# Audio tower on one core: the token-layout load as one 128-row transfer, block rows in clip order, softmax weights placed by DMA

## The chip, the core and the metric

The kernel runs on one core of a Trainium2 chip. The time is device microseconds of that core for one whole execution. The kernel before took 938.38 us as the median of three runs (934.58 to 943.59).

## The reference, cut to what matters

Input `x` is 64 clips of 750 rows of 256 float32 numbers. Each clip is cut into blocks of 16 rows (47 blocks, the last one padded), and each block becomes one token:

```
w     = softmax over the 16 rows of (rows @ w_proj_w + b)
wmean = sum_k w[k] * row[k]
wvar  = sum_k w[k] * (row[k] - wmean)^2 ;  wstd = sqrt(wvar + 1e-8)
bmax  = max over the 16 rows
token = LN(concat(wmean, wstd, bmax) @ s_proj_w + s_proj_b) * ln_g + ln_b + pos_emb[block]
h     = token + attention(LN(token))      # a linear state carried from token to token
out   = h + experts(LN(h))                # 8 experts, two chosen for each token
```

All of it is float32.

## The kernel before, in words

A tile is two consecutive blocks of all 64 clips, so 128 tokens; there are 24 tiles. The kernel reads `x` twice for each tile, in two layouts:

- **`xt` (token layout)**: partition = token, 16 rows x 256 numbers in a line (16 KB a partition, 2 MB a tile). VectorE makes the logits from it (`dots`, L993) and the maxima (L1002 and after).
- **`xx` (block layout)**: partition = a group of 4 rows of one clip (`q`) and one of 32 clips (`b`), 4 slots beside each other (4 KB each, 2 MB a tile). ScalarE squares it (L556) and TensorE sums it with the softmax weights (L752).

The weights of the sums are the softmax exponents `expo` (128 tokens x 16). They must come from the token layout into the block layout (`weight`, 128 x 16). Sixteen small ScalarE copies do this (`place_weights`, L568); GpSimd then spreads them over a mask into `spread` (L445), TensorE sums.

The work is a software pipeline, written by hand: in window k, tile k is loaded, tile k-1 gets logits and squares, tile k-2 its sums, k-3 its projection, k-4 and k-5 the attention, k-6 the experts' shared part and the store. Each engine has a fixed order of steps within a window (`period`), and semaphores between the engines. Nothing else orders the work. Both `xt` and `xx` have two buffers.

SyncE issues every DMA, in program order, on one queue. In window k (`window_of_loads`) it does, in this order: wait for `h3ed` of tile k-6 and store it (L362, two DMAs); wait for `maxed8` of tile k-2 and load `xt` of tile k (L304, two DMAs of 64 partitions); load `pos` of tile k-1 (L355, two DMAs); wait for `summed` of tile k-2 and load `xx` of tile k (L321, four DMAs). Stores begin in window 6. On VectorE, `h3ed` of tile k-6 (L1124) comes after all sixteen `dots` of tile k-1 (L993), and these wait for `xt` of tile k-1.

Tile 0 loads `xt` in four parts (L312). Tile 23, the last, holds one valid block and has loads of its own (L330 to L332 and L344 to L348). After the windows, a routing part (experts by table look-up) ends the kernel.

Of the kernel before, what the change touches and what calls it, by code (L numbers as in the profile page):

```python
# [25 lines left out]
ACT = mybir.ActivationFunctionType  # L26
AX = mybir.AxisListType

P = 128
CLIPS, ROWS, D = 64, 750, 256  # L30
BLOCK = 16
# [3 lines left out]
ST = 4  # L35
JR = 4
Q = BLOCK // JR
BL = P // Q
# [10 lines left out]
C_ID, C_ONES, C_MASK, C_HALF = 0, 128, 256, 288  # L49
# [15 lines left out]
def constants():  # L65


    p = np.arange(P)
    c = np.zeros((P, C_END), np.float32)
    c[:, C_ID:C_ID + P] = np.eye(P)  # L70
    c[:, C_ONES:C_ONES + P] = 1.0
    c[:, C_MASK:C_MASK + BL] = p[:, None] % BL == np.arange(BL)[None, :]
    c[:, C_HALF] = -0.5
    c[:, C_EPS:C_EPS + 4] = (LN_TOK, LN_H, LN_ATT, LN_H)
    c[:, C_VAR], c[:, C_NEG] = VAR_EPS, -1.0
    t = np.arange(TILES)[None, :, None]
    s = np.arange(2)[None, None, :]
    token = (p[:, None, None] % CLIPS) * NBLK + 2 * t + p[:, None, None] // CLIPS
    c[:, C_POS:C_POS + 2 * TILES] = (2 * token + s).reshape(P, -1)
    c[:, C_DESC:C_DESC + E] = E - np.arange(E)  # L80
    c[:, C_LT4:C_LT4 + G * G] = (np.arange(G)[None, :] < np.arange(G)[:, None]).reshape(-1)
    c[:, C_SEL:C_SEL + PAIRS] = p[:, None] % PAIRS == np.arange(PAIRS)[None, :]
    return c


def audio_tower(nc, a, out):
    x = a["x"]
    with ExitStack() as ctx:
# [3 lines left out]
        def sem(name):  # L92
            return ctx.enter_context(nc.semaphore(name))
# [81 lines left out]
        def carve(name, *shape):  # L175
# [37 lines left out]
        xx_in = [sem(f"xx_in{i}") for i in range(2)]  # L213
        first_in = [sem(f"first_in{i}") for i in range(Q - 1)]
        last_xt_in, last_xx_in = sem("last_xt_in"), sem("last_xx_in")
        pos_in = [sem(f"pos_in{i}") for i in range(2)]
        stored = [sem(f"stored{i}") for i in range(2)]
        names = """dot0 dot1 dot2 dot3 maxed8 maxed4 maxed2 maxed1 squared lmaxed exped rdenned spaced spreaded summed
            meaned msqed varred statT reluedv statevac maxT maxTevac
            seeded0 sprojed bn0 mv0 ve0 rstd0 posb h0ced h1ed bn1 mv1 nm1 ve1 rstd1 off1 a_ined aTed aTevac qed ked ved  # L220
            qbed kqed scored nmaxed eed sinved ued qTed uTed tanhed
# [10 lines left out]
        def done(eng, name, tile, lag=0):  # L232

            value = tile[0] + 1 - lag
            if isinstance(value, int):
                if value < 1:
                    return
                value = min(value, TILES)
            eng.wait_ge(S[name], value)

        block = ctx.enter_context(nc.Block())
        def tile_of(h, c):

            return (2 * h + c, c % 2, h + c // 2)
# [23 lines left out]
        def block_ready(eng, tile):  # L268

            t, p, n = tile  # L270
            if is_tile(tile, TILES - 1):
                eng.wait_ge(last_xx_in, 16 * 7)
            else:
                eng.wait_ge(xx_in[p], 16 * ST * (n + 1))

        def token_ready(eng, tile, part):

            t, p, n = tile
            if is_tile(tile, TILES - 1):
                eng.wait_ge(last_xt_in, 16 * 3)  # L280
            elif is_tile(tile, 0) and part < Q - 1:
                eng.wait_ge(first_in[part], 32)
            else:
                eng.wait_ge(xt_in[p], 32 * (n + 1))

        def routed_tiles(eng, routed):

# [11 lines left out]
        def _(sp):  # L299
            def load_token_rows(tile):  # L300
                t, p, n = tile
                done(sp, "maxed8", tile, 2)
                for tl in range(2):
                    sp.dma_start(xt[p][tl * CLIPS:(tl + 1) * CLIPS, :],  # L304
                                 x[:, bass.ds((2 * t + tl) * BLOCK, BLOCK), :].rearrange("b r d -> b (r d)")).then_inc(xt_in[p], 16)

            def load_first_rows():
                for part in range(Q):
                    cols = slice(part * JR * D, (part + 1) * JR * D)
                    for tl in range(2):  # L310
                        rows_of = slice(tl * BLOCK + part * JR, tl * BLOCK + (part + 1) * JR)
                        sp.dma_start(xt[0][tl * CLIPS:(tl + 1) * CLIPS, cols], x[:, rows_of, :].rearrange("b r d -> b (r d)")  # L312
                                     ).then_inc(first_in[part] if part < Q - 1 else xt_in[0], 16)

            def load_block_rows(tile):
                t, p, n = tile
                done(sp, "summed", tile, 2)
                for s in range(ST):
                    tl, bh = s // 2, s % 2
                    src = x[bh * BL:(bh + 1) * BL, bass.ds((2 * t + tl) * BLOCK, BLOCK), :]  # L320
                    sp.dma_start(xx[p][:, 0, s * JR * D:(s + 1) * JR * D],  # L321
                                 src.rearrange("b (q j) d -> q b (j d)", q=Q)).then_inc(xx_in[p], 16)

            def load_last_token_rows(tile):

# [8 lines left out]
            def load_last_block_rows(tile):  # L334

                p = tile[1]
                start = (NBLK - 1) * BLOCK
                full = (Q - 1) * JR
                left = (ROWS - start - full) * D
                done(sp, "summed", tile, 2)  # L340
                for bh in range(2):
                    clips = slice(bh * BL, (bh + 1) * BL)
                    cols = xx[p][:, 0, bh * JR * D:(bh + 1) * JR * D]
                    sp.dma_start(cols[0:(Q - 1) * BL, :],  # L344
                                 x[clips, start:start + full, :].rearrange("b (q j) d -> q b (j d)", q=Q - 1)).then_inc(last_xx_in, 16)
                    sp.dma_start(cols[(Q - 1) * BL:P, 0:left], x[clips, start + full:ROWS, :].rearrange("b j d -> b (j d)")).then_inc(last_xx_in, 16)
                    sp.dma_start(cols[(Q - 1) * BL:P, left:], zeros[0:BL, left:JR * D]).then_inc(last_xx_in, 16)
                sp.dma_start(xx[p][:, 0, 2 * JR * D:4 * JR * D],  # L348
                             zeros[:, :].rearrange("b (r d) -> b r d", r=2)).then_inc(last_xx_in, 16)

            def load_pos(tile):
                t, p, n = tile
                done(sp, "posb", tile, 2)
                for tl in range(2):
                    sp.dma_start(pos[p][tl * CLIPS:(tl + 1) * CLIPS, :],  # L355
                                 a["L0_tok_pos_emb"][bass.ds(2 * t + tl, 1), :].broadcast_to([CLIPS, D])).then_inc(pos_in[p], 16)

            def store(tile, steps=2):
                t, p, n = tile
                done(sp, "h3ed", tile)  # L360
                for tl in range(steps):
                    sp.dma_start(out[:, bass.ds(2 * t + tl, 1), :].rearrange("b t d -> b (t d)"),  # L362
                                 h3[p][tl * CLIPS:(tl + 1) * CLIPS, :]).then_inc(stored[p], 16)

            def window_of_loads(at, k):
                if at(6):
                    store(at(6), 1 if is_tile(at(6), TILES - 1) else 2)
                if at(0):
                    load_last_token_rows(at(0)) if is_tile(at(0), TILES - 1) else load_token_rows(at(0))
                if at(1):  # L370
                    load_pos(at(1))
                if at(0):
                    load_last_block_rows(at(0)) if is_tile(at(0), TILES - 1) else load_block_rows(at(0))

# [8 lines left out]
            sp.dma_start(late[:], a["late_rows"].broadcast_to([P, sum(LATE_ROWS)])).then_inc(mats_in, 16)  # L383
            sp.dma_start(mats[:, n_sproj:], a["mats"][:, n_sproj:]).then_inc(mats_in, 16)
            load_pos(tile_of(0, 0))
            load_block_rows(tile_of(0, 1))
            for k in range(2, LAGS):
                window_of_loads(window(k), k)
# [32 lines left out]
        def _(pool):  # L421
# [18 lines left out]

            def spread_weights(tile):

                done(pool, "spaced", tile)
                done(pool, "summed", tile, 1)
                pool.tensor_tensor(spread[:].rearrange("p s j b -> p (s j) b"),  # L445
                                   weight[:].rearrange("p (c a) -> p c a", a=1).broadcast_to([P, ST * JR, BL]),
                                   block_mask.rearrange("p (a b) -> p a b", a=1).broadcast_to([P, ST * JR, BL]),
                                   ALU.mult).then_inc(S["spreaded"], 1)
# [103 lines left out]
        def _(act):  # L552
# [6 lines left out]
                done(act, "lmaxed", tile)  # L559
                act.activation(expo[tile[1]][:], logit[:], ACT.Exp, bias=neg_lmax[:, 0:1], accum_out=expo_sum[:, 0:1]).then_inc(S["exped"], 1)  # L560

            def place_weights(tile):

                done(act, "exped", tile)
                done(act, "spreaded", tile, 1)
                for s in range(ST):
                    for q in range(Q):
                        last = act.activation(weight[q * BL:(q + 1) * BL, s * JR:(s + 1) * JR],  # L568
                                              expo[tile[1]][s * BL:(s + 1) * BL, q * JR:(q + 1) * JR], ACT.Copy)
                last.then_inc(S["spaced"], 1)  # L570

            def mean_and_square(tile):
                done(act, "summed", tile)
                done(act, "rdenned", tile)
# [82 lines left out]
            def period(at, k):  # L657
# [24 lines left out]
                    ffn_in(at(5))  # L682
                if at(2):
                    mean_and_square(at(2))
                if at(1):
                    place_weights(at(1))
                if at(2):
                    seed_token(at(2))
                    evacuate_maxima(at(2))
# [690 lines left out]
```

## Time and profile before

| | us |
|---|---|
| median of three runs | 938.38 |
| profiled execution, its own time | 946.68 |
| span of the core in the profile | 944.7 |
| VectorE busy | 520.0 |
| TensorE matmul busy | 591.7 |
| ScalarE busy | 422.0 |
| GpSimd busy | 282.2 |
| ScalarE waiting for `xx` from `x` before L556 | 314.8 |

The profile is one execution. No engine is busy for more than two thirds of it. The row on DMA gives the mean busy share of 16 DMA engines in forty slices of the span; a share of 0.25 can mean sixteen engines at a quarter or four engines all the time, and the GB/s beside it says how fast the busy ones go.

### The profile page before, as it was taken

The page shows a single profiled execution, that of the slowest core. Times are in us where ns is not written, and L with a number is a line of the kernel's source. Part 1 is how long each engine was busy: PE and PEld are TensorE (multiplying, and loading weights), DVE is VectorE, ACT ScalarE, POOL GpSimd, SP SyncE. Part 2 cuts the span into 40 slices and gives each one's busy share as a digit, 9 for nine tenths or more (in the row PEclk, how much of TensorE's full clock was granted, in tenths as well). Part 3 has the DMA queues.
Part 4 walks back from the last instruction along what each step waited for, and adds up shares of the span by engine and source line. Part 5 has one row for each costly group of instructions (what it writes and reads, how often), then busy time and mean ns, then how long its engine had stood idle before and what let it go on. Part 6 is the DMA issues. An engine that isn't in the chain of part 4 may idle for free.

```text
span 944.7 us, 10432 instructions
## 1 busy us (share of the span) xinstructions
PE 591.7 (63%) x2530; PEld 340.9 (36%) x2530; DVE 520.0 (55%) x1609; ACT 422.0 (45%) x1096; POOL 282.2 (30%) x474
## 2 busy tenths in 40 slices
PE   0020255359927875775686749838956775798678
PEld 0000122225514542443344425514533443465243
DVE  4030426447825765574575748736846675656653
ACT  0030632635453574266347625744564366553112
POOL 0000125223412432342243324313422343444212
PEclk9995577588868777877896887868777977899969
DMA  6946356453556356536644563565456539201000
GB/s 162 208 160 143 111 115 144 119 127 108 148 110 159 112 144 144 150 108 149 152 136 121 151 149 109 147 137 149 132 129 156 154 110 224 69 7 57 11 4 0
DMA packets 26313, 116.28 MB, mean 123 GB/s; under 512 B 3174, under 2 KB 9782, under 8 KB 22710
## 3 DMA queue, kind: packets, MB, share of 16 engines
q1 hardware_dynamic: 26294, 116.07, 48.3%
q8 instruction: 7, 0.11, 0.1%
q14 instruction: 12, 0.10, 0.0%
HBM read 112.84 MB, written 3.09 MB: 123 GB/s over the span
## 4 chain that ended last, share of the span: by engine, by line
DMA 37%; SPq 20%; PE 15%; ACT 11%; issue 9%; DVE 8%; POOL 1%; DVEq 0%; ACTq 0%; POOLq 0%
DMA xx<-in_x 34%; SPq L321 13%; PE psum L775 4%; ACT weight L568 3%; DVE product L993 3%; DMA xx<-in_zeros 2%; SPq L355 2%; SPq L304 2%; PE psum L792 2%; PE psum L928 1%; SPq L362 1%; PE psum L752 1%; PE psum L937 1%; PE psum L847 1%; DVE bn L1029 1%
## 5 line engine op out<-in xcount | busy, mean ns | idle before, releaser
L556 ACT ACTIVATE xx<-xx 128x4096 f32<-128x4096 f32 x24 | 86.8, 3617 | 322.8 <-DMA xx<-in_x 314.8
L993 DVE CUSTOM_DVE_ANT_0 product<-xt,psum,wproj_b 128x256 f32<-128x256 f32 x384 | 161.5, 475 | 50.5 <-DMA xt<-in_x 48.3
L1023 DVE SCALAR_TENSOR_TENSOR mean_var<-psum,inv_sum,mean_sq 128x256 f32<-128x256 f32 x24 | 11.6, 484 | 259.3 <-ACT mean_sq L576 259.3
L792 PE MATMUL psum<-mats,aT 128*128 128x512 f32 x288 | 137.4, 601 | 0.9 <-ACT aT L622 0.9
L752 PE MATMUL psum<-xx,spread 128*32 128x512 f32 x768 | 90.3, 612 | 50.1 <-POOL spread L445 50.1
L835 PE MATMUL psum<-const,z 128*128 128x128 f32 x48 | 14.8, 407 | 164.0 <-ACT z L611 164.0
L426 POOL TENSOR_TENSOR neg_mean<-mv,const 128x1 f32<-128x1 f32 x48 | 11.2, 234 | 326.2 <-DVE mv L1034 326.2
L775 PE MATMUL psum<-mats,stats 128*128 128x256 f32 x288 | 89.8, 475 | 19.7 <-ACT stats L591 19.7
L775 PEld LDWEIGHTS psum<-mats,stats 128*128 128x128 f32 x288 | 67.9, 245 | 46.9 <-ACT stats L591 34.9
L568 ACT ACTIVATE weight<-expo 32x4 f32<-32x4 f32 x384 | 77.5, 202 | 4.2
L792 PEld LDWEIGHTS psum<-mats,aT 128*128 128x128 f32 x288 | 52.4, 189 | 58.6 <-issue 54.3
L768 PE MATMUL psum<-const,mean_var 128*128 128x128 f32 x96 | 25.8, 421 | 69.1 <-DVE mean_var L1023 69.1
L835 PEld LDWEIGHTS psum<-const,z 128*128 128x128 f32 x48 | 6.4, 185 | 171.3 <-ACT z L611 171.3
L752 PEld LDWEIGHTS psum<-xx,spread 128*32 128x32 f32 x768 | 22.9, 112 | 113.0 <-issue 62.2
L433 POOL TENSOR_TENSOR offset<-neg_mean,rstd 128x1 f32<-128x1 f32 x48 | 55.8, 1162 | 6.9
L429 POOL TENSOR_TENSOR rstd<-ve,const 128x1 f32<-128x1 f32 x96 | 53.1, 553 | 7.5
L1002 DVE TENSOR_TENSOR max<-xt 128x2048 f32<-128x2048 f32 x24 | 54.7, 2280 | 0.0
L461 POOL TENSOR_TENSOR late<-late 128x512 f32<-128x512 f32 x24 | 30.4, 1268 | 66.2 <-DVE late L1093 66.2
L841 PE MATMUL psum<-mats,zT 128*128 128x264 f32 x96 | 46.3, 632 | 1.9 <-ACT zT L643 0.5
L828 PE MATMUL psum<-mats,late 128*128 128x256 f32 x192 | 45.4, 379 | 0.0
L768 PEld LDWEIGHTS psum<-const,mean_var 128*128 128x128 f32 x96 | 16.6, 211 | 77.6 <-DVE mean_var L1023 77.6
L445 POOL TENSOR_TENSOR spread<-weight,const 128x512 f32<-128x512 f32 x24 | 26.1, 1086 | 55.9 <-ACT weight L568 55.9
(158 smaller groups left out, 1141.6 us busy)
## 6 DMA issues: line engine op xcount, KB each, us to landing
xx<-in_x SPq DMA_DIRECT2D x92, 512.0 KB
xt<-in_x SPq DMA_DIRECT2D x44, 1024.0 KB, 15.0
pos<-in_L_tok_pos_emb SPq DMA_DIRECT2D x48, 64.0 KB, 12.4
tower_out<-h SPq DMA_DIRECT2D x47, 64.0 KB, 2.7
mats<-in_mats SPq DMA_DIRECT2D x1, 2828.0 KB, 42.0
xt<-in_x SPq DMA_DIRECT2D x8, 256.0 KB, 6.7
xt<-in_experts SPq DMA_DIRECT2D x1, 2048.0 KB, 21.9
late<-in_late_rows SPq DMA_DIRECT2D x1, 1024.0 KB, 28.9
```

The source lines that it names most:

```text
L321: sp.dma_start(xx[p][:, 0, s * JR * D:(s + 1) * JR * D], src.rearrange("b (q j) d -> q b (j d)", q=Q)).then_inc(xx_in[p], 16)
L429: pool.tensor_tensor(rstd[i][:], ve[i][:], minus_half, ALU.pow).then_inc(S[f"rstd{i}"], 1)
L433: pool.tensor_tensor(offset[i][:], neg_mean[i][:], rstd[i][:], ALU.mult).then_inc(S[f"off{i}"], 1)
L556: act.activation(xx[p][:, 1, :], xx[p][:, 0, :], ACT.Square).then_inc(S["squared"], 1)
L568: last = act.activation(weight[q * BL:(q + 1) * BL, s * JR:(s + 1) * JR], expo[tile[1]][s * BL:(s + 1) * BL, q * JR:(q + 1) * JR], ACT.Copy)
L752: last = pe.matmul(bank[0][s * BL:(s + 1) * BL, :], spread[:, s, j, :], xx[p][:, :, col:col + D], start=(j == 0), stop=(j == JR - 1), tile ...
L775: last = pe.matmul(token_p[:, 0:D], stats[p][:, c, :], sproj[:, c, :], start=False, stop=(c == 5), skip_group_check=True)
L792: last = pe.matmul(to, aT[:, c, :], w[:, c, :], start=(c == 0), stop=(c == 1))
L828: last = pe.matmul(out_p[:, 0:D], oT[p][:, c, :], wo[:, c, :], start=False, stop=(c == NC - 1), skip_group_check=True)
L841: last = pe.matmul(bank[6][:, 0:E + D], zT[:, c, :], gate_up1[:, c, :], start=(c == 0), stop=(c == 1))
L993: last = dve.tensor_tensor_reduce(out=product[:, j, :], in0=xt[p][:, c * D:(c + 1) * D], in1=wproj_p[:, 0:D], scale=1.0, scalar=wproj_b[:, ...
L1002: dve.tensor_tensor(max8[:], xt[p][:, 0:half], xt[p][:, half:], ALU.max).then_inc(S["maxed8"], 1)
```

## The change

1. `xt` is loaded by one DMA a tile into all 128 partitions. Its access pattern on the `x` side was 64 clips x 4096 numbers, twice; it is now 2 blocks x 64 clips x 4096 numbers (`tl b (r d)`). Tile 0's four parts are written alike (2 x 64 x 1024). The last tile's `xt` loads stay.
2. `xx` is loaded with the clip outermost: partition = `b` * 4 + `q` in place of `q` * 32 + `b`. The pattern on the `x` side was 4 x 32 x 1024 numbers; it is now 32 x 4 x 1024. The mask constant follows. The last tile's block rows take 11 DMAs in place of 7.
3. The sixteen ScalarE copies are gone. SyncE issues four DMAs from `expo` to `weight` (32 x 4 x 4 numbers each, 2 KB), after `pos` and before the `xx` load. It waits for `exped` of tile k-1 there, and for `spreaded` of tile k-2. GpSimd's spread waits for their landing (`placed`).

```
-    c[:, C_MASK:C_MASK + BL] = p[:, None] % BL == np.arange(BL)[None, :]
+    c[:, C_MASK:C_MASK + BL] = p[:, None] // Q == np.arange(BL)[None, :]
...
-                for tl in range(2):
-                    sp.dma_start(xt[p][tl * CLIPS:(tl + 1) * CLIPS, :],
-                                 x[:, bass.ds((2 * t + tl) * BLOCK, BLOCK), :].rearrange("b r d -> b (r d)")).then_inc(xt_in[p], 16)
+                sp.dma_start(xt[p][:], x[:, bass.ds(2 * t * BLOCK, 2 * BLOCK), :].rearrange("b (tl r) d -> tl b (r d)", tl=2)).then_inc(xt_in[p], 16)
...
-                    for tl in range(2):
-                        rows_of = slice(tl * BLOCK + part * JR, tl * BLOCK + (part + 1) * JR)
-                        sp.dma_start(xt[0][tl * CLIPS:(tl + 1) * CLIPS, cols], x[:, rows_of, :].rearrange("b r d -> b (r d)")
-                                     ).then_inc(first_in[part] if part < Q - 1 else xt_in[0], 16)
+                    sp.dma_start(xt[0][:, cols], x[:, 0:2 * BLOCK, :].rearrange("b (tl r) d -> tl b (r d)", tl=2)[:, :, cols]
+                                 ).then_inc(first_in[part] if part < Q - 1 else xt_in[0], 16)
...
                     sp.dma_start(xx[p][:, 0, s * JR * D:(s + 1) * JR * D],
-                                 src.rearrange("b (q j) d -> q b (j d)", q=Q)).then_inc(xx_in[p], 16)
+                                 src.rearrange("b (q j) d -> b q (j d)", q=Q)).then_inc(xx_in[p], 16)
...
+            def place_weights(tile):
+                t, p, n = tile
+                done(sp, "exped", tile)
+                done(sp, "spreaded", tile, 1)
+                for s in range(ST):
+                    sp.dma_start(weight[:, s * JR:(s + 1) * JR], expo[p][s * BL:(s + 1) * BL, :].rearrange("b (q j) -> b q j", q=Q)
+                                 ).then_inc(placed[p], 16)
...
                 if at(1):
                     load_pos(at(1))
+                    place_weights(at(1))
...
-                done(pool, "spaced", tile)
+                pool.wait_ge(placed[tile[1]], 16 * ST * (tile[2] + 1))
...
-            def place_weights(tile):
-
-                done(act, "exped", tile)
-                done(act, "spreaded", tile, 1)
-                for s in range(ST):
-                    for q in range(Q):
-                        last = act.activation(weight[q * BL:(q + 1) * BL, s * JR:(s + 1) * JR],
-                                              expo[tile[1]][s * BL:(s + 1) * BL, q * JR:(q + 1) * JR], ACT.Copy)
-                last.then_inc(S["spaced"], 1)
```

On SyncE, in the loop's second window, before. L362 is the store, L304 the `xt` load, L355 `pos`; a row with ISA sets up the address of the DMA after it:

```order
L362 ISA [waits s_h3ed]
L362 DMA tower_out<-h_1 64x256
L362 ISA
L362 DMA tower_out<-h_1 64x256
L304 ISA [waits s_maxed8]
L304 DMA xt<-in_x 64x4096
L304 ISA
L304 DMA xt<-in_x 64x4096
L355 ISA [waits s_posb]
```

The same place of the changed kernel (its store is L360). The wait for `h3ed` and the store still stand ahead of the `xt` load, which is now one DMA:

```order
L360 ISA [waits s_h3ed]
L360 DMA tower_out<-h_1 64x256
L360 ISA
L360 DMA tower_out<-h_1 64x256
L304 ISA [waits s_maxed8]
L304 DMA xt<-in_x 128x1x4096
```

On SyncE, further on in a window, the changed kernel (L353 is `pos`, L368 the weights, L318 the `xx` load):

```order
L353 DMA pos<-in_L_tok_pos_emb 64x256
L368 DMA weight<-expo 128x1x4 [waits s_spreaded,s_exped]
L368 DMA weight<-expo 128x1x4 x3
L318 DMA xx<-in_x 128x1x1024 [waits s_summed]
L318 ISA
L318 DMA xx<-in_x 128x1x1024
```

The weights' wait and their four DMAs stand where before the `xx` load followed `pos` at once.

## Rows read from the trace of the kernel before

**Rows 1.** The page, part 1: busy time of each engine.

```profile
PE 591.7 (63%) x2530; PEld 340.9 (36%) x2530; DVE 520.0 (55%) x1609; ACT 422.0 (45%) x1096; POOL 282.2 (30%) x474
```

**Rows 2.** Waits: engine line <- releaser: us in total, times, longest us.

```profile
ACT xx L556 <- DMA xx<-in_x: 314.8, 22, 41.7
...
DVE product L993 <- DMA xt<-in_x: 48.3, 7, 41.5
```

**Rows 3.** The chain of waits, 380 to 425 us: start us, us, what.

```profile
388.96 0.43 DVE h L1124
...
389.55 0.57 SPq L362
...
395.28 9.07 SPq L321
...
404.54 28.96 DMA xx<-in_x
```

**Rows 4.** Stretches: window: length, engines' busy us; then PEclk, DMA share, GB/s.

```profile
394.00:403.00 9.00, 1.64 (x6) 0.63 (x4) 0.54 (x2) 2.49 (x1) 0.00 (x0) 0.71 1.00 192
411.00:421.00 10.00, 9.26 (x40) 6.95 (x39) 8.32 (x36) 6.52 (x14) 4.99 (x6) 0.98 0.26 106
444.00:454.00 10.00, 9.69 (x40) 7.08 (x39) 8.40 (x38) 6.53 (x14) 4.98 (x6) 0.92 0.26 106
570.00:580.00 10.00, 9.46 (x29) 7.12 (x30) 7.20 (x22) 7.96 (x22) 5.95 (x7) 0.56 0.26 105
```

**Rows 5.** DMA issues: out<-in, count, KB each, median us to landing.

```profile
xx<-in_x SPq DMA_DIRECT2D x92, 512.0 KB
xt<-in_x SPq DMA_DIRECT2D x44, 1024.0 KB, 15.0
pos<-in_L_tok_pos_emb SPq DMA_DIRECT2D x48, 64.0 KB, 12.4
tower_out<-h SPq DMA_DIRECT2D x47, 64.0 KB, 2.7
mats<-in_mats SPq DMA_DIRECT2D x1, 2828.0 KB, 42.0
...
late<-in_late_rows SPq DMA_DIRECT2D x1, 1024.0 KB, 28.9
...
rows<-in_rows SPq DMA_DIRECT2D x1, 772.0 KB, 31.5
mats<-in_mats SPq DMA_DIRECT2D x1, 768.0 KB, 13.7
...
const<-in_const SPq DMA_DIRECT2D x1, 215.5 KB, 2.6
wproj<-in_L_tok_w_proj_w SPq DMA_DIRECT2D x1, 128.0 KB, 3.4
...
xx<-tower_out SPq DMA_DIRECT2D x1, 8.0 KB
```

**Rows 6.** SyncE's DMA issues in order of time: start us, us, line, what.

```profile
2.13 5.05 SPq L312 DMA_DIRECT2D xt<-in_x  x8
...
227.96 1.34 SPq L362 DMA_DIRECT2D tower_out<-h  x2
...
422.83 1.32 SPq L362 DMA_DIRECT2D tower_out<-h  x2
424.44 1.33 SPq L304 DMA_DIRECT2D xt<-in_x  x2
...
777.01 1.17 SPq L362 DMA_DIRECT2D tower_out<-h  x2
...
808.12 1.17 SPq L362 DMA_DIRECT2D tower_out<-h  x2
...
834.65 20.16 SPq L362 DMA_DIRECT2D tower_out<-h  x4
```

**Rows 7.** Timeline of VectorE, one window: from the first logit to `h3`.

```profile
410.71 0.48 DVE L993 CUSTOM_DVE_ANT_0 product<-xt,psum,wproj_b 128x256 f32<-128x256 f32 x1
...
415.88 0.69 DVE L1093 TENSOR_TENSOR late<-psum,state 128x512 f32<-128x512 f32 x1 [1.54 <-ACT late L637]
...
422.22 0.41 DVE L1124 TENSOR_TENSOR h<-psum,h 128x256 f32<-128x256 f32 x1
```

**Rows 8.** The line of the stores, L362: its landing times.

```profile
DMA to landing us min/median/max: 1.9/2.7/17.4
```

**Rows 9.** The page, part 5: groups on ScalarE with their idle time before.

```profile
L556 ACT ACTIVATE xx<-xx 128x4096 f32<-128x4096 f32 x24 | 86.8, 3617 | 322.8 <-DMA xx<-in_x 314.8
...
L568 ACT ACTIVATE weight<-expo 32x4 f32<-32x4 f32 x384 | 77.5, 202 | 4.2
```

More of the change, by code:

```diff
@@ L215, in audio_tower @@
         last_xt_in, last_xx_in = sem("last_xt_in"), sem("last_xx_in")
+        placed = [sem(f"placed{i}") for i in range(2)]
         pos_in = [sem(f"pos_in{i}") for i in range(2)]
         stored = [sem(f"stored{i}") for i in range(2)]
-        names = """dot0 dot1 dot2 dot3 maxed8 maxed4 maxed2 maxed1 squared lmaxed exped rdenned spaced spreaded summed
+        names = """dot0 dot1 dot2 dot3 maxed8 maxed4 maxed2 maxed1 squared lmaxed exped rdenned spreaded summed
             meaned msqed varred statT reluedv statevac maxT maxTevac
@@ L271, in block_ready @@
             if is_tile(tile, TILES - 1):
-                eng.wait_ge(last_xx_in, 16 * 7)
+                eng.wait_ge(last_xx_in, 16 * 11)
             else:
@@ L281, in token_ready @@
             elif is_tile(tile, 0) and part < Q - 1:
-                eng.wait_ge(first_in[part], 32)
+                eng.wait_ge(first_in[part], 16)
             else:
-                eng.wait_ge(xt_in[p], 32 * (n + 1))
+                eng.wait_ge(xt_in[p], 16 * (n + 1))
         def routed_tiles(eng, routed):
@@ L343, in load_last_block_rows @@
                     cols = xx[p][:, 0, bh * JR * D:(bh + 1) * JR * D]
[L344 to L347, printed above, removed]
+                    for q in range(Q - 1):
+                        sp.dma_start(cols[q:P:Q, :], x[clips, start + q * JR:start + (q + 1) * JR, :].rearrange("b j d -> b (j d)")
+                                     ).then_inc(last_xx_in, 16)
+                    sp.dma_start(cols[Q - 1:P:Q, 0:left], x[clips, start + full:ROWS, :].rearrange("b j d -> b (j d)")).then_inc(last_xx_in, 16)
+                    sp.dma_start(cols[Q - 1:P:Q, left:], zeros[0:BL, left:JR * D]).then_inc(last_xx_in, 16)
                 sp.dma_start(xx[p][:, 0, 2 * JR * D:4 * JR * D],
@@ L385, in _ @@
             load_pos(tile_of(0, 0))
+            place_weights(tile_of(0, 0))
             load_block_rows(tile_of(0, 1))
@@ L684, in period @@
                     mean_and_square(at(2))
-                if at(1):
-                    place_weights(at(1))
                 if at(2):
```

## The prediction

> **What bounds the kernel now.** I read the busy shares first: no engine is above 63% of the 944.7 us span [rows 1], so the bound is a wait. The waits name it: ScalarE stands 314.8 us before the squares for `xx` to arrive, VectorE only 48.3 us for `xt` [rows 2]. The chain of waits agrees: within one window it goes from `h3` on VectorE to SyncE's store and loads, then 28.96 us of `xx<-in_x` [rows 3].
>
> Then I asked how the transfers move. While `xx` alone is in flight, the share of the 16 DMA engines (lanes, from here on) is 0.26 and they carry 105 to 106 GB/s, in three windows alike [rows 4]. That is four lanes at 26.5 GB/s, not sixteen at a quarter: in the stretch where `xt` moves, all sixteen are busy (share 1.00) and carry 192 GB/s together [rows 4]. Why four? The `xx` pattern on the `x` side has 4 as its outermost count; `xt`, `pos` and the stores have 64. The list of issues fits: `xx<-in_x` has no landing time, since its landing isn't told sixteen times, once a lane, and neither has `xx<-tower_out` with its 8 rows, while those with 64 or 128 rows have one [rows 5]. So the outermost count limits the lanes. Each of the four lanes carries 512 KB of `xx` and 128 KB of `xt` for a tile, and windows of 32.3 us follow from it: the stores of windows 6 and 23 are issued at 227.96 and 777.01 us, 17 windows apart [rows 6].
>
> **The change, part by part.**
>
> *`xx` in clip order.* The outermost count goes from 4 to 32, and the partition side has 128: sixteen lanes. A lane's share is 128 KB, at 26.5 GB/s 4.9 us in place of 19.8. Alone this would be the gain of the change.
>
> *`xt` in one transfer.* The outermost count on the `x` side goes from 64 to 2. By what `xx` shows, that is two lanes, each with 64 rows of 16 KB, 1,048,576 bytes. At 26.5 GB/s that takes 39.6 us for each tile. The nearest rows bound the speed of a lane from both sides: 26.5 GB/s in the stretches with four lanes, 12 GB/s (192 over 16) in the stretch where `xt` itself moves [rows 4]. I take 26.5, since there the lanes are few, as here; the 12 comes with sixteen lanes writing the same 64 partitions, and in the new load each lane has its own 64. The Trainium skill (DMA: Bandwidth & Descriptors, Why a DMA increments its semaphore by 16) has a rule for it: the largest number up to 16 that divides the outermost counts of both sides, on the lowest-numbered lanes; for 4 it gives the four lanes that rows 4 show, for 2 it gives two, which no row shows.
>
> *Can `xt` hide?* Not behind `xt` of the tile before. In window k SyncE first waits for `h3` of tile k-6 and stores it, and then loads `xt` of tile k; VectorE makes that `h3` behind the sixteen logits of tile k-1, which need `xt` of tile k-1. So each window is a closed loop:
>
> - first logit to the end of `h3`: 422.63 - 410.71 = 11.9 us, of which 1.54 is a wait for ScalarE [rows 7]. ScalarE will be ahead then, so between 10.4 and 11.9; I take 11.2
> - `h3` to SyncE's store 0.2, store to the `xt` issue 1.6 (422.83 to 424.44) [rows 6, 7]
> - the transfer, 39.6 us, and 1.9 from issue to landing beside it, the least that a store took [rows 8]
>
> That is 54.5 us a window. All else fits inside: when the `xt` load is issued, lanes 0 and 1 have long ended `xx` of the tile before (4.9 us behind its `xt`), and the rest of VectorE's window is some 12 us. Against 32.3 us it is 22.2 more, times 17 windows: **+377 us**.
>
> *Before window 6* there is no store, and `xt` loads wait only for maxima two tiles back, so the two lanes never run dry. Up to the landing of tile 5's `xt` each carries 6 x 1024 KB of `xt`, 5 x 128 of `xx`, and a sixteenth of `const` and `wproj` (22 KB), both `mats` (225), `rows` (48), `late` (64) and ten `pos` (40): 7,183 KB, 7.36 MB, 278 us at 26.5 GB/s. It starts at about 3.5 us, just after the first issue [rows 5, 6]; with 11.4 us to `h3` the first store is at 292 us, not 227.96: **+64 us**.
>
> *The end.* The last tile's `xt` keeps its pattern of 64, and its lanes no longer stand behind a backlog of `xx`. From 777.01 to 808.12 is 31.1 us and to 834.65 another 26.5 [rows 6]; I take 8 us less for the two: **-8 us** (0 to -12).
>
> *The sixteen copies* go: 16 x 202 ns = 3.2 us a tile on ScalarE [rows 9]. I cost this at nothing, since ScalarE waits for a load in each window before and after. Without that cover it would be worth 77.5 us at most.
>
> *The four weight DMAs.* No row shows one of 16-byte rows; the nearest are `pos` and the store, about 0.6 us for each issue [rows 6], so 2.4 us on SyncE, behind the `xt` issue and ahead of `xx`. Their wait for the exponents holds back only the `xx` load behind it. On lanes 0 and 1 they stand behind `xt`, so they land when it does, and GpSimd wants them some 7 us into the next window, after it has worked for tile k-5. Zero therefore; were they on the path, issue and landing of 2.7 would be 5.1 us a window. The four more DMAs of the last tile (some 2 us) hide behind compute.
>
> **Sum:** 944.7 + 377 + 64 - 8 = 1378 us of span. The profiled execution's own time is 946.68, 2.0 above its span, and the median of the runs 938.38, 8.3 below that: 1378 + 2 - 8 = **1371 us**, 46% more.
>
> **The rivals.**
>
> *A. The new `xt` load uses all lanes (chance 0.09).* The two blocks and 64 clips would be cut by the 128 partitions. Then `xt` too takes some 5 us, loads vanish behind compute, and the windows fall to what the engines need: 26.5 us in the stretch without loads (808.12 to 834.65, [rows 6]) or a little less, say 25. That saves 17 x 7.3 = 124 us, and with windows of 25 in the head too some 70 there (228 against about 158): 938 - 124 - 70 = 744 us. It decides if the count of lanes follows the partition side alone; against it stands that `xx` had 128 partitions and moved on four. The Trainium skill (the same page, Rules for kernel authors) advises a single 128-partition transfer in place of two to disjoint halves, which read alone would lead here.
>
> *B. A lane at 12 GB/s (0.04).* 87.4 us a transfer and 102.3 a window, 47.8 more than forecast; the head's 7.36 MB take 613 us, 335 more: 1371 + 17 x 47.8 + 335 = 2519 us. It would need the 16 KB rows, not the number of lanes, to be what made it slow.
>
> *C. The weights get on the path (0.04).* SyncE's new wait stands ahead of `xx`, and the spread waits for a landing behind a full lane; at 5.1 us a window, 17 windows, 1371 + 87 = 1458 us. For it: only that nothing like them was measured.
>
> *D. The two lanes never run dry (0.03).* If SyncE got ahead of `h3`, a window would be 1024 + 128 + some 16 KB on a lane, 45 us, and the time 1371 - 17 x 9.4 = 1211 us. The order of SyncE's rows speaks against it.
>
> **The numbers.** The forecast itself has 0.80. Its own range: a lane between 25.5 GB/s (106 over 0.26 x 16) and some 28, that is +-2 us a window, 1.5 for `h3`, and the head with it: 1300 to 1440 us. Taken out to reach C, and with some room below, the range is 1290 to 1465. It leaves out A, B and D, 0.16. The median can't tell less than 1% from no change. Faster by over 1% is A alone, 0.09; within 1%, which would need a coincidence of lane speed and window, 0.01; slower 0.90.
>
> **What would show it.** In the changed kernel's profile: VectorE's wait before the logits for `xt<-in_x` at some 25 to 30 us in each window, in place of ScalarE's for `xx`; a DMA share near 0.13 with about 53 GB/s through most of a window, with a short peak for `xx`; no landing time for the `xt` load, but one for `xx`; stores 54.5 us apart from window 6 on, the first near 292 us; ScalarE's copies gone without trace in the time. Wrong would be: a share near 1 while `xt` moves (A), windows of 45 us (D), or GpSimd waiting for `weight` (C).

## The result and the profile after

The changed kernel takes **1462.04 us** (median of three runs, 1461.47 to 1462.60) against 938.38 us: 1.557 times the time, 95% interval 1.545 to 1.569. The forecast was 1371 us in a range of 1290 to 1465: direction and mechanism as forecast, the size 91 us short. It lies 3 us below the upper end of the stated range, and above the 1300 to 1440 that the forecast gave as its own.

The waits of the changed kernel, largest first (engine line <- releaser: us in total, times, longest):

```profile
DVE product L989 <- DMA xt<-in_x: 850.3, 26, 50.4
...
ACT xx L564 <- DMA xx<-in_x: 129.7, 4, 60.0
```

Against [rows 2] the two have changed places. VectorE now stands 850.3 us before its logits; ScalarE's 314.8 us for `xx` have shrunk to four waits, all in the first windows. From 340 to 1309 us, over 17 windows, VectorE's wait is this, 37.1 us a window:

```profile
DVE product L989 <- DMA xt<-in_x: 631.5, 17, 37.8
```

Stretches of one window of it (window: length, engines' busy us; then PEclk, DMA share, GB/s):

```profile
620.00:632.00 12.00, 7.67 (x41) 5.73 (x39) 4.79 (x8) 7.15 (x18) 4.06 (x6) 1.00 0.14 55
634.00:640.00 6.00, 0.00 (x0) 0.00 (x0) 0.00 (x0) 0.00 (x0) 0.00 (x0) 0.50 0.44 120
640.00:650.00 10.00, 0.00 (x0) 0.00 (x0) 0.00 (x0) 0.00 (x0) 0.00 (x0) 0.50 0.13 54
650.00:658.00 8.00, 0.00 (x0) 0.00 (x0) 0.00 (x0) 0.00 (x0) 0.00 (x0) 0.50 0.51 142
664.00:667.00 3.00, 2.08 (x3) 1.04 (x4) 3.00 (x15) 0.00 (x0) 0.73 (x1) 0.50 0.13 52
669.00:674.00 5.00, 5.00 (x21) 3.17 (x24) 4.90 (x23) 4.38 (x3) 2.64 (x6) 0.95 0.00 0
```

Where [rows 4] had a share of 0.26 and 106 GB/s, there is 0.13 and 54 GB/s: two lanes at 26 GB/s. From 634 to 658 us no engine computes at all. The shares of 0.44 and 0.51 are parts of the `xx` load on sixteen lanes beside it. While both move, every busy lane is slower: 120 GB/s over 0.44 x 16 lanes, and 142 over 0.51 x 16, are 17 GB/s a lane. The transfer of `xt` ends near 662.7 us. The last two rows stand behind it: lanes 0 and 1 first move their own part of `xx`, and then nothing until the next `xt`.

Its list of DMA issues (count, KB each, median us to landing):

```profile
xx<-in_x SPq DMA_DIRECT2D x92, 512.0 KB, 14.0
xt<-in_x SPq DMA_DIRECT2D x22, 2048.0 KB
...
weight<-expo SPq DMA_DIRECT2D x96, 2.0 KB, 10.7
```

The landing time has moved too: `xx` has one and `xt` has lost it, the reverse of [rows 5].

SyncE's issues, of windows 6, 12 and 23 (start us, us, line, what):

```profile
325.07 1.34 SPq L360 DMA_DIRECT2D tower_out<-h  x2
...
614.88 1.35 SPq L360 DMA_DIRECT2D tower_out<-h  x2
616.45 0.60 SPq L304 DMA_DIRECT2D xt<-in_x  x1
617.26 1.22 SPq L353 DMA_DIRECT2D pos<-in_L_tok_pos_emb  x2
618.58 15.68 SPq L368 DMA_DIRECT2D weight<-expo  x4
634.36 22.79 SPq L318 DMA_DIRECT2D xx<-in_x  x4
...
1309.41 1.19 SPq L360 DMA_DIRECT2D tower_out<-h  x2
```

Windows 6 to 23 take (1309.41 - 325.07) / 17 = 57.9 us each, against 32.3 from [rows 6] and 54.5 forecast. The four small weight DMAs occupy SyncE for 15.68 us and the four `xx` issues for 22.79: I read this as a queue that is full behind an `xt` load on two lanes; where `xt` has sixteen lanes (experiment 7) the same four weight DMAs take 2.64 us. The chain of waits shows what a window consists of:

```profile
604.39 0.07 DVE product L989
...
614.29 0.42 DVE h L1120
...
614.88 0.58 SPq L360
...
616.45 46.16 DMA xt<-in_x
```

From the first logit to the end of `h3` 10.3 us, then the store, then `xt`: the closed loop of the forecast, with 46.16 us for the transfer, issue to landing, and not 41.5.

### The profile page after: what moved, and what is told of

The parts are those of the page before. It is cut to its first block, busy times and chain, and to the rows that moved or that the text cites. A ratio compares the mean times of both kernels' runs of the same rounds, so it can differ in the third digit from the quotient of the medians.

```text
span 1460.8 us, 10106 instructions
## 1 busy us (share of the span) xinstructions
PE 570.7 (39%) x2530; PEld 321.2 (22%) x2530; DVE 519.2 (36%) x1609; ACT 352.2 (24%) x712; POOL 280.7 (19%) x474
## 4 chain that ended last, share of the span: by engine, by line
DMA 57%; SPq 13%; DVE 12%; PE 8%; another core or an unknown queue 4%; issue 4%; ACT 1%; POOL 1%; DVEq 0%; ACTq 0%; POOLq 0%
DMA xt<-in_x 53%; DVE product L989 6%; SPq L318 5%; DMA xx<-in_x 3%; SPq L368 3%; PE psum L788 3%; PE psum L824 2%; SPq L360 2%; SPq L309 1%; DVE bn L1025 1%; SPq L353 1%; PE psum L924 1%; SPq L390 1%; DMA xt<-in_zeros 1%
## 5 line engine op out<-in xcount | busy, mean ns | idle before, releaser
L989 DVE CUSTOM_DVE_ANT_0 product<-xt,psum,wproj_b 128x256 f32<-128x256 f32 x384 | 161.8, 477 | 855.5 <-DMA xt<-in_x 850.3
L788 PE MATMUL psum<-mats,aT 128*128 128x512 f32 x288 | 174.7, 740 | 671.9 <-DVE state L1083 671.1
L604 ACT ACTIVATE psum<-rows 128x256 f32<-128x256 f32 x24 | 9.3, 387 | 690.5 <-DVE half_tanh L1108 690.5
L447 POOL TENSOR_TENSOR carried<-state,decay 128x256 f32<-128x256 f32 x24 | 17.4, 727 | 709.9 <-DVE state L1083 709.9
L771 PE MATMUL psum<-mats,stats 128*128 128x256 f32 x288 | 74.7, 414 | 5.7 <-ACT stats L589 5.1
L771 PEld LDWEIGHTS psum<-mats,stats 128*128 128x128 f32 x288 | 57.8, 206 | 21.0 <-ACT stats L589 12.5
L824 PE MATMUL psum<-mats,late 128*128 128x256 f32 x192 | 57.8, 455 | 0.0
L824 PEld LDWEIGHTS psum<-mats,late 128*128 128x128 f32 x192 | 45.3, 250 | 8.4 <-POOL late L469 1.3
L435 POOL TENSOR_TENSOR ve<-mv,const 128x1 f32<-128x1 f32 x96 | 18.5, 193 | 70.7 <-DVE mv L1030 70.7
L989 DVE DVE_READ_ACCUMULATOR2_ANT logit<- 128x1 f32 x384 | 31.8, 83 | 0.0
L1002 DVE TENSOR_TENSOR max<-max 128x1024 f32<-128x1024 f32 x24 | 29.2, 1216 | 0.0
## 6 DMA issues: line engine op xcount, KB each, us to landing
xt<-in_experts SPq DMA_DIRECT2D x1, 2048.0 KB, 11.2
weight<-expo SPq DMA_DIRECT2D x96, 2.0 KB, 10.7
```

Source lines behind the costliest of these rows:

```text
L771: last = pe.matmul(token_p[:, 0:D], stats[p][:, c, :], sproj[:, c, :], start=False, stop=(c == 5), skip_group_check=True)
L788: last = pe.matmul(to, aT[:, c, :], w[:, c, :], start=(c == 0), stop=(c == 1))
L824: last = pe.matmul(out_p[:, 0:D], oT[p][:, c, :], wo[:, c, :], start=False, stop=(c == NC - 1), skip_group_check=True)
L989: last = dve.tensor_tensor_reduce(out=product[:, j, :], in0=xt[p][:, c * D:(c + 1) * D], in1=wproj_p[:, 0:D], scale=1.0, scalar=wproj_b[:, ...
```

## The experiments

Each run stands against the kernel before on the same chip. Windows are measured as above, from the store of window 6 to that of window 23.

**1. `xt` back in two halves.** The changed kernel with one part undone.

```
-                sp.dma_start(xt[p][:], x[:, bass.ds(2 * t * BLOCK, 2 * BLOCK), :].rearrange("b (tl r) d -> tl b (r d)", tl=2)).then_inc(xt_in[p], 16)
+                for tl in range(2):
+                    sp.dma_start(xt[p][tl * CLIPS:(tl + 1) * CLIPS, :],
+                                 x[:, bass.ds((2 * t + tl) * BLOCK, BLOCK), :].rearrange("b r d -> b (r d)")).then_inc(xt_in[p], 16)
```

> The changed kernel with one part undone: xt is loaded again by two DMAs of 64 partitions (tile 0's parts too). Clip-ordered xx and the weight DMAs stay. Theory (the two-lane xt load is the whole loss, and sixteen lanes for xx are a gain): xt takes some 10.5 us (2 MB at 192 GB/s), xx 5, so loads fall behind compute; windows go from 57.9 us to 26.5 or so, the first store from 325 to about 190 us, and the time is about 795 us (770 to 830), below the kernel before. Rival (the weight DMAs and SyncE's new wait cost a window 5 us on the path): about 880 us. Rival (xx on sixteen lanes brings nothing, the lanes were not its limit): about 938 us.

Measured: 711.43 us, 0.763 of before (0.756 to 0.771). So the `xt` transfer is not only the whole loss, it hides a gain of a quarter. How much of that gain is `xx` on sixteen lanes and how much the missing ScalarE copies, no run separates. Windows are 24.9 us ((557.46 - 133.47) / 17). My number of 795 us was too high: I had taken 26.5 us for a window, from the end of the program, and 190 us for the first store, which comes at 133. The chain of waits in one window:

```profile
359.46 0.57 SPq L364
...
361.75 12.02 DMA xt<-in_x
373.99 0.48 DVE product L993
...
383.89 0.43 DVE h L1124
...
386.81 11.76 DMA xt<-in_x
```

The same loop as in the changed kernel, with 12 us in the place of 46.

**2. `xt` in one transfer alone.** The kernel before, its `xx` order and ScalarE copies kept, with the one-DMA `xt` load (the lines with + and - of experiment 1 exchanged, tile 0's alike).

> The kernel before with the one-transfer xt load alone; xx stays on its four lanes and the weights are copied by ScalarE. Theory (outermost count 2 means two lanes): lanes 0 and 1 carry 1024 KB of xt and 512 KB of xx a tile, 60 us a window at 26.5 GB/s, so about 1550 us (1500 to 1640), slower than the full change. Rival (the loss comes from the weight DMAs or from clip order, not from xt): near 938 us.

Measured: 1618.33 us, 1.737 (1.716 to 1.757), in the range given and above its middle; windows of 62.3 us. With experiment 1, which keeps clip order and the weight DMAs and is fast, it leaves the one-transfer `xt` load as the cause of the loss. In this kernel `xx` still moves on four lanes. Where `xt` and `xx` run together the mean share is 0.23, so 3.7 lanes, with 87 GB/s:

```profile
710.00:716.00 6.00, 3.15 (x13) 2.35 (x14) 3.65 (x7) 5.78 (x26) 1.80 (x4) 0.50 0.23 87
```

**3. `xx` made small.** From tile 2 on, each `xx` load of the changed kernel brings 64 of 1024 numbers. The rest of `xx` is left from tiles 0 and 1, so the sums are not those of the reference.

```
-                    sp.dma_start(xx[p][:, 0, s * JR * D:(s + 1) * JR * D],
-                                 src.rearrange("b (q j) d -> b q (j d)", q=Q)).then_inc(xx_in[p], 16)
+                    size = JR * D if isinstance(t, int) and t < 2 else 64
+                    sp.dma_start(xx[p][:, 0, s * JR * D:s * JR * D + size],
+                                 src.rearrange("b (q j) d -> b q (j d)", q=Q)[:, :, 0:size]).then_inc(xx_in[p], 16)
```

> The changed kernel, but from tile 2 on each xx load brings only 64 of a slot's 1024 numbers (the rest of xx is left from tiles 0 and 1, so sums are wrong; the last tile is loaded whole). The number of DMAs, their waits and all compute stay. Theory (xt takes 46.2 us and not 41.5 because the xx load of sixteen lanes runs at the same time and slows the two xt lanes): xt falls to about 41.5 us, windows to 53 us, the time to about 1380 us. Rival (the 4.7 us are in the xt load itself, in its issue or in the small DMAs around it): windows stay near 57.9 us and the time within 1% of 1462 us.

Measured: 1360.79 us, 1.460 (1.443 to 1.478). Windows are 53.8 us ((1206.16 - 290.82) / 17), and `xt` takes, in the chain of waits:

```profile
561.88 41.79 DMA xt<-in_x
...
616.02 41.53 DMA xt<-in_x
...
669.84 41.59 DMA xt<-in_x
```

That is the 41.5 us of the forecast's sum. The 4.6 us between it and 46.16 come with the bytes of `xx`, not with `xt`'s own issue or its rows of 16 KB. But `xx` has bytes on lanes 0 and 1 too, 128 KB each, and these alone would take 4.9 us at 26.5 GB/s: nearly the same number. The trace of the changed kernel keeps the two apart. Its record of single packets (a packet is one row here) has some 60 of the 64 `xx` rows of lanes 0 and 1 behind the end of `xt`, at 0.159 us each, so they did not delay it. In the window shown, 106 of the 128 `xt` rows took 0.61 to 0.62 us, and the other 22, most of them beside `xx` rows on other lanes, up to 1.28 us: in sum 4.9 us more for a lane. Over windows 6 to 22 such slower rows cost 4.1 us a window, and 0.9 in this experiment. So it is the neighbours that slow `xt`.

The first store comes at 290.82 us, where the forecast had 292; the section on the forecast says why this is no confirmation.

**4. `xt` ahead of the store.** The changed kernel with SyncE's order in a window turned.

```
-                if at(6):
-                    store(at(6), 1 if is_tile(at(6), TILES - 1) else 2)
                 if at(0):
                     load_last_token_rows(at(0)) if is_tile(at(0), TILES - 1) else load_token_rows(at(0))
+                if at(6):
+                    store(at(6), 1 if is_tile(at(6), TILES - 1) else 2)
```

> The changed kernel with SyncE's order in a window turned: the xt load of tile k is issued ahead of the wait for h3 and the store. Theory (a window is a closed loop: xt lands, logits, h3, store, next xt, so that the lanes stand still for some 12 us): the loop opens, two lanes never run dry, a window is 45 us plus the 4.7 us of slowing by xx, so about 50 us, and the time about 1325 us (1250 to 1350). Rival (the two lanes are bound by something else than the late issue): 1462 us as before.

Measured: 1317.09 us, 1.413 (1.396 to 1.430); windows of 49.4 us. SyncE's issues:

```profile
610.50 0.57 SPq L304 DMA_DIRECT2D xt<-in_x  x1
623.41 1.38 SPq L360 DMA_DIRECT2D tower_out<-h  x2
...
658.31 0.57 SPq L304 DMA_DIRECT2D xt<-in_x  x1
```

The next `xt` is now queued before the last one has landed. The 8.5 us a window that this gives are the standstill of the two lanes in the closed loop: in the changed kernel they end their part of `xx` at 667.5 us and start on the next `xt` at 676.4. The slowing by `xx` stays: for its 1168 KB a lane alone would need the 45 us of rival D, and the window is 49.4.

**5. The weight DMAs on ScalarE's queue.** SyncE waits for no exponents.

```
-                    place_weights(at(1))        # SyncE, between pos and xx
...
+            def place_weights(tile):            # ScalarE, after mean_and_square
+                done(act, "exped", tile)
+                done(act, "spreaded", tile, 1)
+                for s in range(ST):
+                    act.dma_start(weight[:, s * JR:(s + 1) * JR], ...).then_inc(placed[p], 16)
```

> The changed kernel with the four weight DMAs issued by ScalarE on its own queue, where its sixteen copies stood; SyncE waits for no exponents and issues xx straight behind pos. Theory (the weights are off the path, since the window is set by xt's two lanes, and xx slows xt wherever it runs beside it): 1462 us within 1%. Rival (SyncE's new wait and the four issues, 16 us a window in the trace, hold something up that the window waits for): windows some 3 to 5 us shorter, 1375 to 1410 us.

Measured: 1466.37 us, 1.578 (1.564 to 1.592); windows of 58.1 us. The weights land in 3.8 us instead of 10.7, and it changes nothing. This matters since rival C's number, 1458 us, is the nearest to what was measured: right in size, by a mechanism that isn't there.

**6. Halves, and `xt` ahead of the store.** Experiments 1 and 4 together.

> The kernel with xt in two DMAs of 64 partitions (711 us), and the xt load of tile k issued ahead of the wait for h3 and the store. Theory (its window of 25.0 us is still the closed loop: 11.3 us to h3, 1.8 to the issue, 12 for xt): with the loop open the window falls to what the engines need, VectorE busy for 20 us of it, so 21 to 22.5 us, and the time to about 660 us (640 to 680). Rival (the window of 25 us is compute's own): no change from 711 us.

Measured: 634.68 us, 0.683 (0.678 to 0.687), a little below the range given. Windows are 20.5 us ((484.79 - 135.77) / 17), and a stretch of two of them:

```profile
300.00:341.00 41.00, 37.81 (x196) 22.13 (x192) 39.65 (x125) 27.97 (x56) 21.78 (x37) 1.00 0.83 216
```

VectorE, the third number, is busy for 39.65 of 41 us: compute bounds the kernel at last.

**7. Tokens in clip order too.** Partition = 2 x clip + block, so that the outermost count of `xt` is 64 on 128 partitions in one DMA. The positions, the store and the last tile's loads follow (not shown).

```
-                sp.dma_start(xt[p][:], ....rearrange("b (tl r) d -> tl b (r d)", tl=2)).then_inc(xt_in[p], 16)
+                sp.dma_start(xt[p][:], ....rearrange("b (tl r) d -> b tl (r d)", tl=2)).then_inc(xt_in[p], 16)
...
-                    src = x[bh * BL:(bh + 1) * BL, bass.ds((2 * t + tl) * BLOCK, BLOCK), :]
-                                 src.rearrange("b (q j) d -> b q (j d)", q=Q)
+                    src = x[s * CLIPS // ST:(s + 1) * CLIPS // ST, bass.ds(2 * t * BLOCK, 2 * BLOCK), :]
+                                 src.rearrange("b (g j) d -> b g (j d)", g=2 * Q)
...
-                pool.tensor_tensor(decayed[:], state[tile[1]][:, :, 0:CLIPS], decay[:], ALU.mult)
+                pool.tensor_tensor(decayed[:], state[tile[1]][:, :, 0:P:2], decay[:], ALU.mult)
```

> The changed kernel with tokens in clip order in their layout too (partition = 2 x clip + block), so that xt is one DMA with outermost count 64 on 128 partitions; xx, mask, states, stores and positions follow, and SyncE's order is the change's. Theory (a DMA reaches full speed with an outermost count that is a multiple of 16 and with all 128 partitions; the 12 GB/s a lane of the 64-partition loads comes from the 64 partitions): xt lands in 6 to 7 us, the loop of 11.4 + 1.8 + 7 is 20 us, the window is bound by VectorE at 20 to 22 us, the time about 650 us (630 to 675). Rival (192 to 200 GB/s is what all lanes together get from HBM, whatever the partitions): xt 12 us as with two halves, 711 us. Rival (one DMA into 128 partitions with outermost count 64 still moves on few lanes): over 900 us.

Measured: 640.40 us, 0.689 (0.684 to 0.694); windows of 20.7 us, in SyncE's order of the change. One transfer for `xt` is thus no bad idea; its outermost count of 2 was. While it moves, the sixteen lanes carry 434 GB/s; in experiment 1, with halves, 199 (a transfer counts where it starts, so that a share can pass 1):

```profile
304.00:306.00 2.00, 0.75 (x5) 0.51 (x6) 1.93 (x7) 1.75 (x6) 0.70 (x3) 1.00 1.03 434
```

```profile
364.00:372.00 8.00, 6.73 (x38) 5.20 (x37) 5.24 (x10) 6.79 (x15) 4.06 (x6) 1.00 0.95 199
```

**8. Clip order and `xt` ahead of the store.**

> Clip-ordered tokens as in the run before, and the xt load issued ahead of the store. Theory (loads are hidden either way): within 2% of the clip-ordered kernel without it, 630 to 670 us. Rival (the closed loop still sets its window): 15 to 40 us faster than it.

Measured: 632.45 us, 0.681 (0.676 to 0.685), some 8 us below experiment 7 and, with intervals that overlap, level with experiment 6. By the two traces, whose spans are 631.0 and 637.7 us, some 3 us of it lie in the 17 windows (20.5 against 20.7 us each), and some 4 in the work behind them, where the last tile is done. In all three kernels VectorE waits for `xt` less than 20 us in total.

## Why the forecast was right in kind and 91 us short

The mechanism was right; that the number fell into the stated range was in part luck. The forecast's own range was 1300 to 1440 us, and 1462 lies outside it. The end at 1465 was there to take in rival C (1458 us), whose mechanism experiment 5 excludes.

- **Four lanes for `xx`, two for the new `xt`:** right. The share of 0.13 with 54 GB/s shows it, and experiments 1 and 2 show that this transfer alone makes the loss. The rule of the Trainium skill on the outermost counts (DMA: Bandwidth & Descriptors, Why a DMA increments its semaphore by 16) gave two lanes, and the trace agrees.
- **The closed loop:** right, shown by experiment 4. Its parts were 10.3 us to `h3` (forecast 11.2), 0.2 and 1.6 to the `xt` issue (as forecast), and 46.2 for the transfer. VectorE's wait was to be 25 to 30 us a window and is 37.1: the transfer is longer, and the rest of VectorE's window is 20.8 us and not 24.5 or more.
- **The step that was mis-sized: the transfer at 39.6 + 1.9 = 41.5 us.** It held that "all else fits inside" the window. It does in time, but not in bandwidth: I had counted `xx` as traffic on lanes 0 and 1 that comes before or after, not as fourteen other lanes that move beside them. Experiment 3 takes their bytes away and gets 41.5 to 41.8 us. 57.9 against 54.5 us is 3.4 x 17 = 58 us of the 91. The transfer alone would have made it 4.7 x 17 = 80; the term to `h3`, 0.9 us a window too high, hid part of the error.
- **The head:** 325 us to the first store, forecast 292, so 33 us more. With small `xx` loads it is 291, but that is not the forecast's 292 come true: the forecast counted `xx` on lanes 0 and 1, and experiment 3 leaves out three tiles of it, 15 us at 26.5 GB/s. Of the 34 us between the two kernels some 19 are thus slowing by `xx`. The other 14 us of the 33 stand in both kernels, and part of them is a step that failed: "the two lanes never run dry". SyncE, held by the weights and `xx`, issues tile 2's `xt` at 111.45 us, when the last row of tile 1's has been through since 104.3. The rest stays open.

```profile
72.14 19.55 SPq L368 DMA_DIRECT2D weight<-expo  x4
91.73 19.68 SPq L318 DMA_DIRECT2D xx<-in_x  x4
111.45 0.55 SPq L304 DMA_DIRECT2D xt<-in_x  x1
```

- **The end:** 1460.8 - 1309.4 = 151.4 us after the last window's store against 167.7, so 16 us less and not 8, outside the 0 to 12 given. 58 + 33 - 8 = 83 us of span; the rest of the 91 is that this kernel's median and its profile lie within 2 us of each other, where the forecast had taken off 8.3.
- **ScalarE's copies and the weight DMAs at nothing:** right for the DMAs, by experiment 5. No run takes away the copies alone. That SyncE would be held for 38 us a window over eight issues was not foreseen; from window 6 on it cost nothing.
- **Rival A** (all lanes, 744 us) had a sound picture of what the transfer could be: with two halves the same kernel takes 711 us. It only needs a pattern that gets the lanes. **Rivals B and D** did not come: a lane kept 26 GB/s where it moved alone, and the loop stayed closed until experiment 4 opened it (1317 us; D had 1211, without the slowing by `xx` and without the longer head).

## What to carry to other kernels

Before one DMA replaces several, read its access pattern as it will be issued. Here the outermost count on the `x` side decided how many DMA engines worked for it: 4 gave four, 2 blocks x 64 clips gave two, and 16, 32 and 64 gave sixteen. The first two wrote 128 partitions all the same. A share of DMA time near 1/4 or 1/8 with some 26 GB/s for each busy engine is the sign, as is a missing landing time in the list of issues. Where a load is issued behind a wait for the result that the last load made possible, transfer and compute add up; issue it first.

## What the runs showed of the hardware

- **Which partitions are written sets the speed too.** `xt` as loads of 64 adjacent partitions on sixteen lanes ran at 199 GB/s, the same bytes into 128 partitions at 434 GB/s (experiments 1 and 7). It is not the number of partitions. The last tile's load brings the same 64 rows of 14 KB from `x` in every kernel. The changed kernel writes them to partitions 0 to 63, experiment 7 to every second of the 128, and they land in 6.9 and in 4.8 us:

```profile
xt<-in_x SPq DMA_DIRECT2D x1, 896.0 KB, 6.9
```

```profile
xt<-in_x SPq DMA_DIRECT2D x1, 896.0 KB, 4.8
```

  By the packet records such a row takes its lane a median of 1.11 us in the first kernel and 0.54 in the second. The 12 GB/s a lane in [rows 4], loads of 64 adjacent partitions, fits this. What adjacent partitions share was not tried.
- **A wide load slows a narrow one beside it:** 2 MB of `xx` on sixteen lanes added 4.6 us to the 41.6 us of `xt` on two. Through which shared part was not tried.
- **A full lane seems to hold the issuing engine** (read from the times, no run changes this alone): behind an `xt` load on two lanes four DMAs of 2 KB took SyncE 15.7 us; in the clip-ordered kernel they take 2.6:

```profile
302.14 2.64 SPq L366 DMA_DIRECT2D weight<-expo  x4
```

- **Not explained:** with an outermost count of 16 and 8 runs of 4 KB each, `xx` moved at 246 GB/s (experiment 7), with 32 and 4 runs at 416 GB/s (experiment 1), both on all lanes and 128 partitions:

```profile
308.00:314.00 6.00, 5.71 (x25) 3.80 (x23) 5.89 (x25) 4.03 (x10) 3.65 (x6) 1.00 1.03 246
```

```profile
374.00:378.00 4.00, 1.92 (x4) 0.68 (x4) 4.00 (x18) 0.00 (x0) 0.73 (x1) 1.00 1.02 416
```
